# Tower of window pooling, attention and gated experts on one core: value products, folds, half steps and gate turns at other places of the loop

### What is the reference?

```python
# 1. window pooling, 9 rows per window: 742 rows per batch are left
score = einsum('nwsu,u->nws', tanh(qry[:, :, None, :] + key + b), v)
h = einsum('nwsc,nws->nwc', x_win, softmax(score))
# 2. attention of one head over the 742 rows of a batch
q, k, v = split(layernorm(layernorm(h)) @ qkv_w + qkv_b, 3)
attn = softmax(q @ k.T + rel_bias) * scale
h = h + layernorm((attn @ v) @ proj_w + proj_b)
# 3. experts: 8 of them, all computed, weighted by the two largest gates
probs = softmax(layernorm(h) @ gate_w + gate_b);  cw = top2(probs)
for e in range(8):
    out += cw[:, e:e+1] * (gelu(xf @ W1[e] + b1[e]) @ W2[e] + b2[e])
return h + out
```

### What does the change do?

The products of a group with the values move from the two iterations 3g+4 and 3g+5 to 3g+3 (two thirds) and 3g+4 (one third); group 0 goes whole into iteration 4. The turning back and the fold of group g move from iteration 3g+6 (slots 1 and 3 of the expert stage for group 6) to 3g+5. The value rows of batches 1 to 3 move from iterations 4, 10, 13 to 6, 12, 18, ahead of `scores`. In the half steps, products of two float32r matmuls over a high and a low part of rows and weights become one float32 matmul over 64 rows, and VectorE no longer forms the low parts. The gates of batch 1 take the Tanh form (four more VectorE operations and no Exp), and the gate work moves to later slots, as the tables show.

```diff
-        wqk_h, wqk_l = sb("wqk_h", [128, 2, 2 * C], F32R), sb("wqk_l", [128, 2, 2 * C], F32R)
-        hS = sb("hS", [128, 2, NP], F32R)
+        hS = sb("hS", [128, 2, NP])
...
-        PE_POST = by_slot((15, 15.5, 16, 21.5), (22, 22.5, 23) + x(7), x(7.5, 11, 11.5, 23), x(27.5, 31, 31.5, 39.5))
-        ACT_POST = by_slot((15, 16, 18, 22), (22, 23) + x(0, 7), x(8, 11, 15, 23), x(28, 31, 35, 40))
-        DVE_POST = by_slot((10,) * 3 + (12,) * 5 + (14,) + (17,) * 4 + (18,) * 3 + (19,) * 3 + (20,) * 3 + (21,) * 4,
-                           (15,) * 3 + (19,) + (20,) * 4 + (22,) + x(0) * 8 + x(2) * 9,
-                           (22,) * 3 + x(1) * 5 + x(4) + x(14) * 8 + x(16) * 3 + x(18) * 4 + x(20) * 2,
-                           x(8) * 3 + x(22) * 5 + x(26) + x(34) * 9 + x(36) * 4 + x(38) * 4)
-        POOL_POST = by_slot((9, 12), (15, 20), (22,) + x(2), x(15, 23))
+        PE_POST = by_slot((15, 15.5, 16, 21.5), (22, 22.5, 23) + x(7.5), x(11.5, 15, 15.5, 27), x(31, 31.5, 35, 43))
+        ACT_POST = by_slot((15, 16, 18, 22), (22, 23) + x(2, 8), x(12, 15, 19, 27), x(31, 32, 37, 43))
+        DVE_POST = by_slot((9,) * 3 + (11,) * 5 + (13,) + (17,) * 4 + (18,) * 4 + (19,) * 3 + (20,) * 3 + (21,) * 3,
+                           (14,) * 3 + (18,) + (19,) * 4 + (21,) + x(0) * 9 + x(2) * 8,
+                           (22,) * 3 + x(4) * 5 + x(10) + x(18) * 8 + x(20) * 4 + x(24) * 3 + x(26) * 2,
+                           x(8) * 3 + x(22) * 5 + x(28) + x(36) * 4 + x(38) * 6 + x(40) * 3 + x(42) * 4)
+        POOL_POST = by_slot((9, 12), (14, 20), (22,) + x(5), x(15, 23))
...
-        HALVES = {6: (0,), 7: (1,), 8: (2, 3), 9: (4, 5), 10: (6,), 11: (7, 8), 12: (9,), 13: (10,), 14: (11,)}
-        VALUES = {4: 1, 10: 2, 13: 3}
+        HALVES = {6: (0,), 7: (1, 2), 8: (3, 4), 9: (5,), 10: (6,), 11: (7, 8), 13: (9,), 14: (10, 11)}
+        VALUES = {6: 1, 12: 2, 18: 3}
+        WEIGHTED = {4: (0, 0, 1, 2)}
+        for g in range(1, NG - 1):
+            WEIGHTED[GT * g + 3] = (g, 0, 1)
+            WEIGHTED[GT * g + 4] = (g, 2)
+        FOLDED = {GT * g + 5: g for g in range(NG - 1)}
-        GELU = 2
+        GELU = 1
...
-            def weights_split():
-                flat_w = wqk[:, :, :, :].rearrange("p n d c -> p n (d c)")
-                dve.wait_ge(prep_dve, 3)
-                nc.vector.tensor_copy(wqk_h[:, :, :], flat_w).then_inc(prep_dve, 1)
-                dve.wait_ge(prep_dve, 8)
-                nc.vector.tensor_tensor(wqk_l[:, :, :], flat_w, f32(wqk_h[:, :, :]),
-                                        ALU.subtract).then_inc(prep_dve, 1)
...
 def half_split(u):
-                if kind == 0:
-                    dve.wait_ge(half_h, high_copies(u))
-                    ins = nc.vector.tensor_tensor(hS[C:128, b - 2, c], ps[C:128, 7, 0:HALF], f32(hS[C:128, b - 2, c]),
-                                                  ALU.subtract)
-                if kind == 1:
+                if kind < 2:
                     return
...
 vector loop, iteration n
+                if n in VALUES:
+                    values_biased(VALUES[n])
+                for u in HALVES.get(n, ())[:-1]:
+                    half_split(u)
                 if n + 2 < B * NT:
                     scores(n + 2)
...
-                for u in HALVES.get(n, ()):
+                for u in HALVES.get(n, ())[-1:]:
                     half_split(u)
-                if n >= 2 * GT and n % GT == 0:
-                    attention_out(n // GT - 2)
+                if n in FOLDED:
+                    attention_out(FOLDED[n])
...
 vector loop, slot k
-                if k == 1:
-                    attention_out(NG - 2)
...
 scalar loop, iteration n
-                if n % GT == 0 and n >= 2 * GT:
-                    sums_out(n // GT - 2)
+                if n in FOLDED:
+                    sums_out(FOLDED[n])
...
 tensor: half_step(u)
-                    n, x = 2 - kind, hS[:, b - 2, HALF * h:HALF * h + HALF]
-                    ins = split_mm(ps[:, 7, 0:HALF], [(wqk_h[:, n, :], x), (wqk_l[:, n, :], x)])
+                    rows = slice(C * h, C * h + C)
+                    ins = mm(ps[:, 7, 0:HALF], wqk[rows, 2 - kind, :, :].rearrange("p d c -> p (d c)"),
+                             hS[rows, b - 2, HALF * h:HALF * h + HALF], start=True, stop=True)
...
 tensor loop, iteration n
+                if n in VALUES:
+                    value_rows(VALUES[n])
+                for u in HALVES.get(n, ())[:-1]:
+                    half_step(u)
                 if n + 2 < B * NT:
                     scores(n + 2)
...
-                if n in VALUES:
-                    value_rows(VALUES[n])
-                for u in HALVES.get(n, ())[:1]:
-                    half_step(u)
+                if len(HALVES.get(n, ())) == 1:
+                    half_step(HALVES[n][0])
...
-                if n % GT == 0 and n >= 2 * GT:
-                    values_rows(n // GT - 2)
-                if n % GT == 1 and n > GT:
-                    values(n // GT - 1, 0)
-                if n % GT == 2 and n > GT:
-                    values(n // GT - 1, 1, 2)
+                if n in FOLDED:
+                    values_rows(FOLDED[n])
+                if n in WEIGHTED:
+                    values(*WEIGHTED[n])
...
 tensor loop, slot k
                 if k == 3:
-                    values_rows(NG - 2)
                     values(NG - 1, 0, 1, 2)
```

More of the change, by code:

```diff
@@ L250, in low_copies @@
         def low_copies(u):
-            return 4 * (u // 6) + (min(u % 6 + 1, 2) if u % 6 < 4 else u % 6 - 1)
+            return 2 * (u // 6) + max(u % 6 - 3, 0)
         def tanhs_until(k, r):
@@ L641, in half_split @@
                 c = slice(HALF * h, HALF * h + HALF)
-                if kind == 0:
-                    dve.wait_ge(half_h, high_copies(u))
-                    ins = nc.vector.tensor_tensor(hS[C:128, b - 2, c], ps[C:128, 7, 0:HALF], f32(hS[C:128, b - 2, c]),
-                                                  ALU.subtract)
-                if kind == 1:
+                if kind < 2:
                     return
[L648 to L651, removed]
+                dve.wait_ge(half_mm, u + 1)
+                nc.vector.tensor_scalar(qS[b][:, c], ps[:, 7, 0:HALF], qkc[:, 0:1], None, ALU.add).then_inc(half_l, 1)
             queries()
@@ L818, in _ @@
                     first_moments(2, 1, 2, 3, 4)
-                if n in VALUES:
-                    values_biased(VALUES[n])
-                if n == 4:
-                    weights_split()
                 if n == 5:
@@ L1027, in _ @@
                     half_high(u)
-                if n == B * NT - 1:
-                    sums_out(NG - 2)
                 for b, part in ACT_POST.get(n, ()):
@@ L1049, in _ @@
             mm, tp = nc.tensor.matmul, nc.tensor.transpose
[L1051 to L1055, removed]
             def keys_queries(j):
@@ L1199, in value_rows @@
                     pe.wait_ge(q_out, 2)
+                if b >= 1:
+                    pe.wait_ge(o_read, 2 * b - 1)
                 if b >= 2:
-                    pe.wait_ge(half_l, low_copies(6 * (b - 2) + 1))
-                    pe.wait_ge(o_read, b)
+                    pe.wait_ge(half_h, high_copies(6 * (b - 2) + 1))
                 for i in range(NT):
@@ L1207, in value_rows @@
                     else:
-                        x, w = f32(hS[:, b - 2, tile]), wvp[:, :]
+                        x, w = hS[0:C, b - 2, tile], wvp[0:C, :]
                     ins = mm(ps[0:P, 6, C * i:C * i + C], x, w, start=True, stop=True)
@@ L1216, in half_step @@
                     pe.wait_ge(q_out, 2)
-                    pe.wait_ge(prep_dve, 9)
                 if u > 0:
-                    pe.wait_ge(*((half_h, high_copies(u - 1)) if (u - 1) % 6 in (2, 3) else (half_l, low_copies(u - 1))))
+                    pe.wait_ge(*((half_h, high_copies(u - 1)) if (u - 1) % 6 < 4 else (half_l, low_copies(u - 1))))
                 if kind == 0:
@@ L1290, in values @@
                 if pairs[0] == 0:
-                    pe.wait_ge(v_ev, (2, 2, 3, 4, 4, 4, 4, 4)[g])
+                    pe.wait_ge(v_ev, (1, 2, 2, 3, 3, 4, 4, 4)[g])
                 for m in (2 * p + side for p in pairs for side in range(2)):
```

### What did one profiled run look like?

The page is one execution under the profiler, slowest core; times in us unless marked ns, Lnnn a source line. Parts: engine busy times, 40 slices in busy tenths (PEclk is TensorE's granted clock), DMA queues, the critical chain, the costliest instruction groups (busy, mean ns, idle before and its releaser), DMA issues.

```text
span 191.3 us, 3677 instructions
## 1 busy us (share of the span) xinstructions
PE 171.5 (90%) x1252; PEld 97.2 (51%) x1252; DVE 133.5 (70%) x408; ACT 111.8 (58%) x231; POOL 60.7 (32%) x82
## 2 busy tenths in 40 slices
PE   6999899879989799898999996798995999899994
PEld 6644268448857354544556443543642355344444
DVE  4299697668577773686695898189599847944660
ACT  0478657256375696658576886295564455576540
POOL 4000001202500608725307112720773443345230
PEclk9999999999999999999999999999998899999999
DMA  4316139500000000000000000961940259039501
GB/s 108 88 33 139 19 39 206 68 3 0 2 0 3 0 0 3 2 3 2 0 3 0 0 5 7 206 118 17 224 92 0 43 133 198 0 88 215 107 14 29
DMA packets 17042, 10.60 MB, mean 55 GB/s; under 512 B 11394, under 2 KB 16642, under 8 KB 17024
## 3 DMA queue, kind: packets, MB, share of 16 engines
q1 hardware_dynamic: 16416, 10.31, 26.9%
q10 hardware_dynamic: 608, 0.06, 0.2%
HBM read 9.51 MB, written 0.86 MB: 54 GB/s over the span
## 4 chain that ended last, share of the span: by engine, by line
PE 62%; DVE 22%; issue 8%; ACT 7%; POOL 0%; DVEq 0%; POOLq 0%; ACTq 0%
PE ps L1381 10%; PE ps L1373 8%; PE ps L1098 5%; PE ps L1266 5%; PE ps L1294 4%; DVE ts L690 3%; PE ps L1280 3%; PE ps L1063 3%; PE ps L1150 3%; PE ps L1328 3%; PE ps L1153 2%; PE ps L1232 2%; PE ps L1320 2%; PE ps L1209 2%; PE ps L1054 1%
## 5 line engine op out<-in xcount | busy, mean ns | idle before, releaser
L1041 ACT ACTIVATE ts<-ps,b1s 128x378 f32<-128x378 f32 (+1 forms) x64 | 31.9, 570 | 18.1 <-PE ps L1373 18.1
L690 DVE CUSTOM_DVE_ANT_0 ts<-ps,hankel 126x742 f32<-126x742 f32 x24 | 22.2, 929 | 12.6 <-PE ps L1266 12.0
L980 ACT ACTIVATE xT<-ts,nmax 126x742 f32<-126x742 f32 x24 | 21.9, 914 | 9.0 <-DVE nmax L690 8.9
L989 ACT ACTIVATE pT<-ps 126x384 f32<-126x384 f32 (+1 forms) x48 | 20.6, 482 | 7.7 <-PE ps L1280 7.4
L1381 PE MATMUL ps<-ts,w2s 128*64 128x378 f32 (+1 forms) x128 | 24.9, 510 | 0.0
L1373 PE MATMUL ps<-nS,w1s 64*128 64x378 f32 (+1 forms) x128 | 24.8, 497 | 0.0
L385 POOL TENSOR_TENSOR ln<-ln,half_neg 126x6 f32<-126x6 f32 x4 | 5.9, 1479 | 59.1 <-DVE ln L584 59.1
L1266 PE MATMUL ps<-kS,qk 64*126 64x372 f32 x96 | 20.6, 501 | 0.5 <-DVE qk L650 0.3
L1294 PE MATMUL ps<-pT,vals 126*64 126x378 f32 x96 | 18.6, 496 | 1.9 <-DVE vals L627 1.9
L1280 PEld LDWEIGHTS ps<-ident,xT 62*126 62x126 f32 (+1 forms) x288 | 11.8, 138 | 10.0 <-issue 6.5
L356 DVE TENSOR_TENSOR ts<-qbuf,kbuf 128x765 f32<-128x765 f32 x18 | 16.0, 948 | 1.0 <-ACT kbuf L894 1.0
(11 more groups left out here) (179 smaller groups left out, 302.2 us busy)
## 6 DMA issues: line engine op xcount, KB each, us to landing
gb<-gate_rows SPq DMA_DIRECT2D x8, 378.0 KB, 6.1
qk<-gate_rows SPq DMA_DIRECT2D x8, 378.0 KB, 6.3
xT<-in_x_columns SPq DMA_DIRECT2D x2, 375.0 KB, 3.9
hankel<-table_ext SPq DMA_DIRECT2D x1, 675.3 KB
xr<-in_x SPq DMA_DIRECT2D x4, 157.5 KB
w1s<-in_L_ffn_W SPq DMA_DIRECT2D x2, 256.0 KB
out<-h SPq DMA_DIRECT2D x3, 157.5 KB
w2s<-in_L_ffn_W SPq DMA_DIRECT2D x1, 256.0 KB
```

What stands on the lines that cost most here:

```text
L690: nc.vector.tensor_tensor_reduce(out=sc[:, i % 2, :].rearrange("p (h m) -> p h m", h=2), in0=s, in1=bias, scale=-1.0, scalar=BIG, op0=ALU. ...
L980: nc.scalar.activation(pr[:, i % 2, 0:NW], sc[:, i % 2, :], ACT.Exp, bias=nmax[:, i % 2:i % 2 + 1], scale=-1.0, accum_out=rsum[:, i:i + 1] ...
L989: nc.scalar.activation(pT[:, g % 2, :, t, q], ps[0:P, 4 + h, 0:NT * w].rearrange("p (m n) -> p m n", n=w), ACT.Copy).then_inc(pT_ev, 1)
L1041: nc.scalar.activation(ge[:, k % RG, 0:w], ps[:, k % 4, 0:w], ACT.Gelu, bias=b1s[:, k % E:k % E + 1]).then_inc(gelu_done, 1)
```

### How fast was the old version?

| what | before |
|---|---|
| device time, median of 3 runs | 195.19 us (193.04 to 196.86) |
| time of the profiled execution | 193.1 us |
| span of the profiled execution | 191.3 us |
| TensorE matmuls busy | 171.5 us (90%) |
| VectorE busy | 133.5 us (70%) |
| ScalarE busy | 111.8 us (58%) |
| GpSimd busy | 60.7 us (32%) |
| mean granted TensorE clock | 0.99 |
| granted clock from 147 to 150 us | 0.52 |
| table load ahead of the first Gelu, at | 124.5 us, 1.28 us long |
| first Gelu starts at | 125.8 us |

### Did it help?

The kernel now needs 5.6% more time.

The changed kernel takes 205.8 us (median of 4 runs, 204.82 to 205.91) where the kernel before took 195.5 us (median of 4) on the same chip: the ratio is 1.056, with a 95% interval of 1.0454 to 1.0666. It is slower by 10.3 us. The profiled execution of the kernel before was its shortest (193.1 us) and that of the kernel after was one of its longest (205.9 us), so the two traces lie 12.8 us apart.

A forecast was written before the change was run, and what follows sets the result against it. TensorE was taken to bound the kernel in both stages, with small waits for VectorE. The terms -2.8 - 1.0 - 1.0 - 1.0 + 2.0 gave -3.8 us and, with a little more, 190.8 us, range 186.5 to 194.5.

The forecast's parts named there:

- the way to 197 us: Strongest counter-case: batch 2's longer wait drops the clock, late gates hold gated products; attention gains 3 us, 5 us lost.
- Half steps: Attention: eight float32 products over 64 rows, 0.43 us each, replace float32r pairs of 0.77 us, saving about 2.8 us.
- Wait for biased values: Attention: value rows made well ahead of the group take away about half of the value products' 1.9 us wait, 1.0 us.
- Folds and VectorE's freed work: Low parts no longer formed on VectorE and folds out of the expert stage save 1 us, mostly hidden behind TensorE.
- First Gelu and batch 1's turning: Expert stage: first Gelu free of batch 1's Exp, later turning behind earlier gates; saves about 1 us of 4.8 us waits.
- Gates of batch 2: Expert stage: batch 3's moments and one more gated product inside batch 2's gate chain lengthen its wait by about 2 us.

### Why was the prediction wrong?

The prediction was a sum: less TensorE work and shorter waits in the attention, a gain ahead of the first Gelu, and a loss in the gates of batch 2. It came to 190.8 us; the kernel took 205.8 us. The step that failed worst is a term that the sum does not have: the gate work of batch 3, which the change shifts as well, stands at nothing in it, and only the way to 197 us names late gates of that batch.

The main cause of the measured outcome is the place of this work in VectorE's order. With the four pieces of the gate chain of batch 3 moved one slot earlier on VectorE, and nothing else changed, the kernel took 200.8 us instead of 205.8. In the changed kernel the chain stands behind the gated product of slot 35, which itself waits for `down` products, and the output sums of slot 41 stand in front of the gate values; TensorE waited 3.7 us at the turning, and its clock then stood at half speed until about 183 us. With all tables of the row and gate work put back the kernel took 198.4 us. The second cause is the value rows of batch 1, which now wait for the fold of group 0: with those put back alone it took 202.5 us, with both put back 194.7 us, the time of the kernel before.

Point by point:

- **Batch 3, no term in the sum.** The prediction went through the shift for batch 2 alone. For batch 3 the logits moved from behind the `down` products of slot 31 to ahead of those of slot 35, and the chain from slots 34 to 38 to slots 36 to 42. So its beginning fell behind a gated product, and the output sums of slot 41 came into it. This order alone was worth 5.0 us.
- **Half steps, forecast -2.8 us; this step failed too, at both of its prices.** One float32 product over 64 rows was priced by the scores at 0.43 us, against 0.77 us for a float32r pair. The 0.77 us add the busy time of two groups whose records overlap: from start to start a pair takes 0.55 us. The new product takes 0.86 us of busy time (eight in 6.9 us), and by itself 0.73 us from start to start. So the change takes no TensorE work out; it adds up to 8 x 0.18 = 1.4 us, an estimate, and less where the product runs beside transposes or scores. The scores come as two products, on rows 0 to 63 and 64 to 127, and share their time; a half step brings one product at a time. The Trainium skill says this in "TensorE: Matmul & The Clock Gate", section "Why this matters for your kernels": a single product over 32 rows takes as long as one over 128, and the gain lies in products on different row groups running at once. The trace agrees for 64 rows: two float32 products over 128 rows that were added in one run took about 0.73 us each from start to start, as long as one over 64 rows by itself, and the scores took 0.43 us of busy time each in their pair.
- **Wait for biased values, forecast -1.0 us; the term came, and another wait with it.** That wait fell from 1.9 to 0.5 us. But the value rows had been put behind the fold that frees their PSUM bank, and the prediction did not look at what they would wait for in the new place. TensorE waited 1.25 us for the fold, and its clock was then at half speed from about 67.6 to 74 us. With two products that nobody reads filling this wait the clock stayed up, and the stretch was 2.9 us shorter.
- **Folds and VectorE's freed work, forecast -1.0 us; not shown.** With the two causes above put back, what is left of the change, the half steps included, runs at 0.9994 of the kernel before. A small gain of the folds against a small loss of the half steps would look the same.
- **First Gelu and batch 1's turning, forecast -1.0 us; a gain that was lost again.** From the last score pass to the first Gelu it took 8.1 us instead of 11.9. But slots 0 to 16 then took 18.6 us instead of 15.1, with new waits of TensorE for the last fold (1.5 us) and for the normalized rows of batch 2 (1.2 us). With all tables back these slots took 16.0 us, and the first Gelu came 2.3 us later. The Tanh form and the slots of batches 1 and 2 were not run apart.
- **Gates of batch 2, forecast +2.0 us; right in kind, too large.** The moments of batch 3 do stand in that chain, and the wait grew from 2.1 to 3.1 us. But no fall of the clock came behind it in the profiled execution, and slots 16 to 28 took 13.3 us, as against 13.4 before.
- **The way to 197 us.** It foresaw a fall of the clock behind a longer wait and late gates, and the time came out on its side. But it put the fall behind batch 2's wait, where the profiled execution has none, and counted on 3 us gained in the attention, which lost about 3.5 us instead.

The range was too narrow also for another reason: it priced waits by their own length. The wait for the fold and the wait for batch 3's gates cost more than that, because a stretch at half clock followed: 2.9 us in the first place, where the wait was 1.25 us long, and 5.0 us in the second, where it was 3.7.

### What carries over to other kernels?

When a producer and its consumer are both moved in programs that run in order, list what stands between the producer's input and its last operation in the new order, for every batch: one slot on an engine that is busy 65% of the time decided 5 us here. Price an operation by a row of the same kind in the same company: a product that runs paired with another on the other half of the rows shares its time, and one by itself does not. Read its price from start to start, since the durations of neighbouring products overlap. Before work is moved up to be ready in time, look at what frees the buffer that it writes: the wait for values went away here and a wait for the bank took its place.

### What did the runs show of the hardware?

The granted clock of TensorE fell from 2.4 to 1.2 GHz somewhere in each of these kernels, and the length of a wait did not tell whether a fall followed. In the changed kernel a wait of 1.25 us in iteration 6 was followed by half clock, and a wait of 3.1 us for batch 2's gates was not; with the slots of batch 3 put back the same 3.1 us were followed by a clock of 0.52 from 156 to 162 us, and with VectorE's order for batch 3 moved by one slot by 0.72.

Other falls came at new places: with the wait of iteration 6 filled, at 90 to 96 us and at 126 to 132 us (0.72 in both); with the value rows back, at 120 to 132 us (0.68 and 0.75). That taking one fall away brings the next is not shown. The kernel with VectorE's order for batch 3 moved has the attention of the changed kernel and fell to 0.72 at 126 to 132 us too, where the changed kernel's trace reads 1.00. The clock also differs between executions of one program: the kernel with the filled wait had means of 0.965 to 0.982 and took 205.1 to 203.1 us. Each trace is one execution, so where a fall stands in it is not a fixed property of the kernel.

Some small VectorE operations of 0.2 us took 0.8 to 1.0 us. One of them stands in the gate chain of batch 3 of the changed kernel, beside a GpSimd addition; a later operation of the same shape, with no GpSimd operation beside it, took 0.21 us:

```profile
170.56 0.83 POOL L458 TENSOR_TENSOR kbuf<-kbuf 128x364 f32<-128x364 f32 x1 [1.32 <-DVE kbuf L834]
...
170.63 0.83 DVE L752 TENSOR_TENSOR pt<-pt,pm 126x48 f32<-126x48 f32 x1
...
173.09 0.21 DVE L762 TENSOR_TENSOR pt<-pt,pm 126x48 f32<-126x48 f32 x1
```

The Trainium skill, "SBUF — State Buffer", section "SBUF: two separate sides", says that the two engines share one pair of ports, and that a VectorE operation with two SBUF inputs and a GpSimd operation that reads SBUF hold it in turn, each for its whole length. The trace agrees in this case: the GpSimd addition ends at 171.39 us and the VectorE operation that started beside it at 171.46. That this lengthens the chain by some 0.6 us is read from the rows, and no run tried it without the addition. It does not decide the wait for batch 3: with the chain one slot earlier two such operations (0.95 and 0.83 us) stand in it, and the wait is 1.0 us.
